# Four fused graph layers, 16 groups of 512 rows: normalised rows turned by DMA instead of on TensorE, loops written out

### What does this kernel compute?

```python
# x: (128, 64, 512) float32, adj: (64, 64)
h = relu(layernorm(x)); x = x + (norm_adj @ (h @ W0) + b0)               # layer 0
h = relu(layernorm(x)); q, k, v = h @ Wq.T, h @ Wk.T, h @ Wv.T           # layer 1
rel = adj.T * (q @ k.T); x = x + (rel / norm(rel, rows)) @ v
h = relu(layernorm(x)); q, k, v = split(h @ w_qkv)                       # layer 2: 8 heads of 64
o = softmax(mask(q @ k.T * s)) @ v @ w_proj + b; x = x + o + layernorm(o) * gamma + beta
h = relu(layernorm(x)); q, k, v = h @ Wq + bq, h @ Wk + bk, h @ Wv + bv  # layer 3: 8 heads of 64
x = x + softmax(q @ k.T * s + mask) @ v
```

### Which lines change?

The normalised rows of layers 1, 2 and 3 are no longer turned on TensorE. ScalarE applies the normalisation twice, once into the float32 tile and once into the high fp16 half of h16; GpSimd (layers 1 and 2) or VectorE (layer 3) subtracts to make the low half; and one transposing DMA per tile turns both halves, 128 rows by 1024 fp16, from h16 into ht_b (layer 1) or ht_a (layers 2 and 3). The values of layer 1 move to v_nat. The low halves of layers 1 and 2 take no PSUM bank any more, and the counts of the banks' jobs shrink with it. The loop over groups 2 to 15 is written out on every engine, and the queue that issues DMAs is written out too. The first two turned softmax tiles of layer 3 (turn_weights) move from the end of a body to the start of the next, between the queries of layer 2, and the orders of the other engines follow.

The core of the diff:

```diff
@@ -77,14 +77,17 @@
         h_b = sb("h_b", [P, 2, D], F32)
         h_a = sb("h_a", [P, 2, D], F32)
-        ht_b_hi, ht_b_lo = (sb(f"ht_b_{s}", [P, NC, ROWS], F16) for s in ("hi", "lo"))
-        ht_a_hi, ht_a_lo = (sb(f"ht_a_{s}", [P, NC, ROWS], F16) for s in ("hi", "lo"))
+
+        h16 = sb("h16", [P, NT, 2, D], F16)
+        ht_b, ht_a = (sb(n, [P, 2 * NC, ROWS], F16) for n in ("ht_b", "ht_a"))
+        ht_b_hi, ht_b_lo = ht_b[:, 0:NC, :], ht_b[:, NC:2 * NC, :]
+        ht_a_hi, ht_a_lo = ht_a[:, 0:NC, :], ht_a[:, NC:2 * NC, :]
         q_hi, q_lo = (sb(f"q_{s}", [P, NJ, NT * B2, P], F16) for s in ("hi", "lo"))
         k_hi, k_lo = (sb(f"k_{s}", [P, NC, ROWS], F16) for s in ("hi", "lo"))
         qb_hi, qb_lo = k_hi, k_lo
-        vb_hi, vb_lo = (sb(f"vb_{s}", [P, NT, D], F16) for s in ("hi", "lo"))
         v_nat = sb("v_nat", [P, NT, 2, D], F16)
+        vb_hi, vb_lo = v_nat[:, :, 0, :], v_nat[:, :, 1, :]
         pt_hi, pt_lo = (sb(f"pt_{s}", [P, 2, H, P], F16) for s in ("hi", "lo"))
...
@@ -181,6 +173,8 @@
         rstd_ready = [sem(f"rstd_ready{i}") for i in range(NL)]
         nbias_ready = [sem(f"nbias_ready{i}") for i in range(4)]
         h_ready = [sem(f"h_ready{i}") for i in range(4)]
+        hl_ready = [None] + [sem(f"hl_ready{i}") for i in range(1, 4)]
+        htb_in, hta_in = ([sem(f"{n}{t}") for t in range(NT)] for n in ("htb_in", "hta_in"))
         xb0_ready = sem("xb0_ready")
...
+            def turn_rows(L, g):
+                for t in range(NT):
+                    sp.wait_ge(hl_ready[L], 4 * g + t + 1)
+                    if L == 2 and g:
+                        sp.wait_ge(p_done, NPJ * (g - 1) + J_V[3] + t + 1)
+                    ht, landed = (ht_b, htb_in) if L == 1 else (ht_a, hta_in)
+                    sp.dma_start_transpose(ht[:, :, t * P:(t + 1) * P], h16[:, t, :, :].rearrange("p s d -> p (s d)"))\
+                      .then_inc(landed[t], 16)
+
+            def load_weights(first_n, last_n):
+                for n in range(first_n, last_n):
+                    name, src, slot = loads[n]
...
             load_rows(0)
+            load_weights(0, 4)
+            turn_rows(1, 0)
+            load_weights(4, len(loads))
             load_rows(1)
-            with sp.Fori(2, GROUPS) as i:
-                load_rows(i)
-                store_rows(i - 2)
-            store_rows(GROUPS - 2)
-            store_rows(GROUPS - 1)
+            turn_rows(2, 0)
+            for i in range(1, GROUPS + 2):
+                if i >= 2:
+                    store_rows(i - 2)
+                if i < GROUPS:
+                    turn_rows(1, i)
+                if i <= GROUPS:
+                    turn_rows(3, i - 1)
+                if i + 1 < GROUPS:
+                    load_rows(i + 1)
+                if i < GROUPS:
+                    turn_rows(2, i)
...
@@ -349,17 +364,11 @@
                 pe.wait_ge(b_lo, NB * g + J_ADJ + t + 1)
                 rows_product(dst, "W0", HT_B, t).then_inc(b_done, 1)
-            def turn1(g, t):
-                dst = b_bank(g, J_T1 + t)
-                pe.wait_ge(h_ready[1], 4 * g + t + 1)
-                for c in range(NC):
-                    mm = pe.transpose(dst[:, c * P:(c + 1) * P], h_b[:, t % 2, c * P:(c + 1) * P], ident[:, :])
-                mm.then_inc(b_done, 1)
-
             def query1(g, c):
                 dst = b_bank(g, J_M1 + c)
                 if c == 0:
-                    pe.wait_ge(b_lo, NB * g + J_T1 + NT)
+                    for t in range(NT):
+                        pe.wait_ge(htb_in[t], 16 * (g + 1))
                 cols_product(dst, "M1", HT_B, c).then_inc(b_done, 1)
             def relation1(g):
...
@@ -406,17 +415,11 @@
                     pe.wait_ge(p_lo, NPJ * g + j - 1)
                 return bank_p[j % 2]
-            def turn(L, g, t):
-                dst = w_bank(w_turned(L, g) + t, t)
-                pe.wait_ge(h_ready[L], 4 * g + t + 1)
-                for c in range(NC):
-                    mm = pe.transpose(dst[:, c * P:(c + 1) * P], h_a[:, t % 2, c * P:(c + 1) * P], ident[:, :])
-                mm.then_inc(w_done, 1)
-
             def query(L, g, c):
                 dst = p_bank(g, J_Q[L] + c)
                 if c == 0:
-                    pe.wait_ge(w_lo_s, w_turned(L, g) + NT)
+                    for t in range(NT):
+                        pe.wait_ge(hta_in[t], rows_in(L, g))
                 cols_product(dst, f"Q{L}", HT_A, c).then_inc(p_done, 1)
...
@@ -479,16 +482,18 @@
                     if a:
                         query(2, ga, t)
                     if p:
-                        attend(3, gp, t)
-                        turn_weights(3, gp, t + 2)
+                        turn_weights(3, gp, t)
                 for t in range(2, 4):
                     if a:
                         query(2, ga, t)
                     if p:
-                        attend(3, gp, t)
+                        attend(3, gp, t - 2)
+                        turn_weights(3, gp, t)
                 for t in range(NT):
                     if a:
                         key(2, ga, t)
+                    if p and t < 2:
+                        attend(3, gp, t + 2)
                     if b:
                         adj0(gb, t)
                 if first:
...
@@ -545,66 +541,38 @@
                     turn_v1()
                     conv_m1()
                 if b:
-                    for t in range(3):
+                    for t in range(NC):
                         query1(gb, t)
-                if a:
-                    turn(3, ga, 0)
-                if b:
-                    query1(gb, 3)
-                if a:
-                    turn(3, ga, 1)
                 if first:
                     conv_v1()
                 if b:
                     value1(gb, 0)
-                if a:
-                    turn(3, ga, 2)
-                if b:
                     relation1(gb)
-                if a:
-                    turn(3, ga, 3)
-                if b:
                     value1(gb, 1)
                     square_sum1(gb)
+                    value1(gb, 2)
+                    value1(gb, 3)
                 if second:
                     conv_all()
-                for t in range(2):
+                for t in range(NT):
                     if a:
                         query(3, ga, t)
                     if b:
-                        value1(gb, t + 2)
-                for t in range(2, 4):
-                    if a:
-                        query(3, ga, t)
-                    if b:
-                        out1(gb, t - 2)
-                for t in range(2):
-                    if a:
+                        out1(gb, t)
+                if a:
+                    for t in range(NC):
                         key(3, ga, t)
-                    if b:
-                        out1(gb, t + 2)
-                if a:
-                    key(3, ga, 2)
-                    key(3, ga, 3)
                     value(3, ga, 0)
                     scores(3, ga, 0)
-                for t in range(1, 4):
-                    if a:
+                    for t in range(1, 4):
                         scores(3, ga, t)
                         value(3, ga, t)
-                    if b:
-                        turn(2, gb, t - 1)
-                if b:
-                    turn(2, gb, 3)
-                if a:
-                    turn_weights(3, ga, 0)
-                    turn_weights(3, ga, 1)
                 if first:
                     set_up_done()
             body(0, None, None)
             body(1, 0, None)
-            with pe.Fori(2, GROUPS) as i:
+            for i in range(2, GROUPS):
                 body(i, i - 1, i - 2)
             body(None, GROUPS - 1, GROUPS - 2)
             body(None, None, GROUPS - 1)
...
@@ -639,25 +607,50 @@
                 act.wait_ge(setup_v, 11)
                 act.wait_ge(blocks_zero, 1)
-            def relu(L, src, h, t, g, free_sem, free_at):
-
+            def relu(L, src, h, t, g):
                 act.wait_ge(nbias_ready[L], 4 * g + t + 1)
-                if counts(free_at):
-                    act.wait_ge(free_sem, free_at)
-                act.activation(h[:, t % 2, :], src[:, t, :], ACT.Relu, bias=nbias[:, L, t:t + 1],
-                               scale=rstd[:, L, t:t + 1]).then_inc(h_ready[L], 1)
+                norm = dict(bias=nbias[:, L, t:t + 1], scale=rstd[:, L, t:t + 1])
+                if L == 0:
+                    act.activation(h[:, t % 2, :], src[:, t, :], ACT.Relu, **norm).then_inc(h_ready[0], 1)
+                else:
+                    act.activation(h[:, t % 2, :], src[:, t, :], ACT.Relu, **norm)
+                    act.activation(h16[:, t, 0, :], src[:, t, :], ACT.Relu, **norm).then_inc(h_ready[L], 1)
             def relu0(g, t):
-                relu(0, x_in, h_b, t, g, b_done, NB * g + (J_T1 + t + 3 - NB if t < 2 else J_ADJ + t - 1))
+                if t >= 2:
```

(202 more changed lines are left out.)

55 lines of the change are left out of this document (4 added, 51 removed).

### Where does the old version spend its time?

How to read it: one execution, slowest core, us unless ns; L and a number is a source line. 1 busy time by engine, 2 the same in 40 slices (tenths; PEclk the granted TensorE clock), 3 DMA queues, 4 the chain that set the end, 5 groups by cost and what they waited for, 6 DMA issues and landing times.

```text
span 2368.3 us, 46182 instructions
## 1 busy us (share of the span) xinstructions
PE 2230.7 (94%) x16753; PEld 1232.3 (52%) x16753; DVE 1674.8 (71%) x2827; ACT 1018.8 (43%) x1649; POOL 952.8 (40%) x1438
## 2 busy tenths in 40 slices
PE   7899999999999999999999999999999999999977
PEld 4455555545555555555545555455555545555534
DVE  4686767767677776676867677776677867767765
ACT  3534434444444434444444344444444444344423
POOL 4253434425343353444434344253433434444332
PEclk9899999999999999999999999999999999999988
DMA  4200000000000100000000000100001000000000
GB/s 165 89 1 24 15 19 20 1 29 9 19 20 1 37 1 19 19 11 27 1 24 15 19 20 1 33 6 19 20 1 37 1 20 19 18 21 1 15 5 18
DMA packets 26410, 49.65 MB, mean 21 GB/s; under 512 B 3520, under 2 KB 3520, under 8 KB 26176
## 3 DMA queue, kind: packets, MB, share of 16 engines
q1 hardware_dynamic: 26176, 46.45, 6.0%
HBM read 29.66 MB, written 16.78 MB: 20 GB/s over the span
## 4 chain that ended last, share of the span: by engine, by line
PE 66%; DVE 19%; issue 9%; ACT 4%; POOL 1%; DVEq 0%; DMA 0%; SPq 0%; ACTq 0%; POOLq 0%
PE bank_p L272 39%; PE bank_b L272 14%; DVE pt_lo L1091 4%; PE bank_s L440 4%; DVE bn L957 4%; PE bank_b L330 2%; DVE q_lo L1049 2%; PE bank_b L374 2%; ACT pt_hi L730 2%; DVE work L1112 2%; DVE x_late L1116 2%; PE bank_w L448 1%; DVE ht_b_lo L971 1%; PE bank_w L413 1%; DVE ht_a_lo L971 1%
## 5 line engine op out<-in xcount | busy, mean ns | idle before, releaser
L1349 POOL TENSOR_SCALAR var_eps<-mean_var 128x1 f32<-128x1 f32 x320 | 78.1, 244 | 885.1 <-DVE mean_var L960 882.1
L272 PE MATMUL bank_p<-ht_a_hi,Q_hi 128*128 128x512 f16 x512 | 207.1, 404 | 48.4 <-issue 30.8
L1367 POOL TENSOR_TENSOR work<-work,row_max 128x512 f32<-128x512 f32 x128 | 133.4, 1042 | 193.9 <-DVE row_max L1078 193.7
L272 PE MATMUL bank_p<-ht_a_lo,Q_hi 128*128 128x512 f16 x512 | 205.9, 402 | 0.0
L272 PE MATMUL bank_p<-ht_a_hi,Q_lo 128*128 128x512 f16 x512 | 205.4, 401 | 0.0
L1091 DVE SCALAR_TENSOR_TENSOR pt_lo<-bank_w,pt_hi 64x512 f16<-64x512 f32 x256 | 176.3, 689 | 41.0 <-ACT pt_hi L730 37.2
L1352 POOL TENSOR_TENSOR rstd<-var_eps,neg_half 128x1 f32<-128x1 f32 x320 | 191.2, 598 | 26.6
L272 PE MATMUL bank_p<-ht_a_hi,K_hi 128*128 128x512 f16 x512 | 194.2, 379 | 4.8 <-DVE q_lo L1049 4.3
L272 PE MATMUL bank_p<-V_hi,ht_a_hi 128*128 128x512 f16 x512 | 194.1, 379 | 0.0
L272 PE MATMUL bank_p<-ht_a_lo,K_hi 128*128 128x512 f16 x512 | 194.0, 379 | 0.0
L272 PE MATMUL bank_p<-ht_a_hi,K_lo 128*128 128x512 f16 x512 | 194.0, 379 | 0.0
(11 more groups left out here) (171 smaller groups left out, 6030.0 us busy)
## 6 DMA issues: line engine op xcount, KB each, us to landing
x_in<-in_x_dram SPq DMA_DIRECT2D x64, 256.0 KB, 2.6
out_dram<-x_late SPq DMA_DIRECT2D x64, 256.0 KB, 2.0
x_mid<-in_L_gnn_weight_dram SPq DMA_DIRECT2D x1, 1024.0 KB, 7.5
x_late<-in_L_gnn_Wq_dram SPq DMA_DIRECT2D x1, 1024.0 KB, 10.8
work<-in_L_gnn_Wk_dram SPq DMA_DIRECT2D x1, 1024.0 KB, 13.0
x_mid<-in_L_gnn_Wv_dram SPq DMA_DIRECT2D x1, 1024.0 KB, 8.1
x_late<-in_L_gnn_w_qkv_dram SPq DMA_DIRECT2D x1, 1024.0 KB, 5.2
work<-in_L_gnn_w_qkv_dram SPq DMA_DIRECT2D x1, 1024.0 KB, 7.5
```

The lines of the kernel that those rows point to most:

```text
L272: mm = pe.matmul(dst, lhs[a], rhs[b], start=(n == 0), stop=(n == 3 * len(pairs) - 1))
L1367: pool.tensor_tensor(heads, heads, row_max[:, t, :].unsqueeze(2).broadcast_to((P, H, N)), ALU.subtract).then_inc(sub_ready[L], 1)
```

### How fast was the old version?

| | |
|---|---|
| time, median of 3 runs | 2370.76 us (2364.77 to 2371.95) |
| profiled execution, span | 2368.3 us |
| TensorE matmuls busy | 2230.7 us, 94% |
| VectorE busy | 1674.8 us, 71% |
| ScalarE busy | 1018.8 us, 43% |
| GpSimd busy | 952.8 us, 40% |
| DMA queue of the data | 46.45 MB, 6.0% of 16 engines' span |
| chain that ended last | PE 66%, DVE 19%, issue 9%, ACT 4%, POOL 1% |

### What happened to the run time?

Run time went up by 1.2%.

The changed kernel takes 2398.3 us (2395.6 to 2402.5), the kernel before 2371.1 us beside it: ratio 1.0124, 95% interval 1.0107 to 1.0142. It is 1.2% slower; the forecast was 2305 us.

A forecast was written before the change was run, and what follows sets the result against it. TensorE, busy 94% of the span, was taken to bound the kernel's middle. 2370.8 - 83 - 8 + 12 + 16 - 10 + 15 gave about 2313, and shrinking waits of the weights' turns 2305 us, range 2240 to 2385.

The forecast's parts named there:

- The layer-1 stretch: Before layer-1 queries: rows pass ScalarE twice, GpSimd and DMA; about 1 us of waiting per group, +16 us.
- The turns: On TensorE's path: 192 tile turns removed at 0.43 us each, 83 us off.
- The group boundary: Between groups: 4 us transfer replaces loop-end issue gap; 14 boundaries 0.6 us shorter (-8), two new 6 us gaps (+12).
- The waits of the turns: On TensorE: waits belonging to the removed tile turns fall away, -10 us.
- The waits of the softmax turns: Weights' turns after pt_lo: their 10 us of waits shrink since they stand later, taking about 2313 to 2305 us.
- Filling and draining: Pipeline's start and end: lengthened by the same chain of rows without other work to hide it, +15 us.
- The strongest way to the other side: Transposing DMA at 7 us: 16 boundaries and each layer-1 query some 3 us more, near 2400 us; slower 0.17.

### Why was the prediction wrong?

The forecast was faster, 2305 us within 2240 to 2385; measured were 2398.3 us, 1.2% slower than before. It said that taking 192 turns off TensorE gives 83 us, that the gap of the loop's end is replaced by about as long a wait for a transposing transfer, and that the longer way of the rows (ScalarE twice, GpSimd, DMA) costs about 1 us a group.

**The main cause.** Two new kinds of waiting on TensorE, at the boundary between groups and in the stretch of layer 1's queries and values, took more time than the turns gave back, and only the written-out loops kept the loss at 27 us. The written-out loops alone took 2288.4 us, 79 us less than the kernel before beside them (ratio 0.9665, 0.9649 to 0.9681). The rest of the change therefore costs 110 us: against the kernel with only the loops written out, it takes 63 us of busy time off TensorE (2203.5 to 2140.6) and adds 170 us of idle time (83 to 253). A run shows a large part of either kind by taking it away. Giving layer 2's turned rows a buffer of their own, so that the transfer no longer waits for layer 3's last value product, gave 65 us. Letting ScalarE read layer 1's query banks before it waits for layer 3's statistics gave another 42 us, to 2291.3 us.

**The layer-1 stretch, forecast at +16 us: this step failed.** The forecast priced only the way of the turned rows to the first layer-1 query, about 1 us a group, and they nearly come in time: TensorE waited for them 1.9 us in all. It did not follow what the added work does to the other work in the queues of ScalarE and GpSimd, and from there to the PSUM banks of the queries and values. TensorE's waits on the low halves of layer 1's queries and values came to 55.7 + 34.0 + 15.1 = 105 us, against 8 us before: 97 us where 16 were forecast. In one body GpSimd's first output addition of layer 2 starts 3.3 us before the first query instead of 8.2 us; layer 3's statistics come late; ScalarE waits for them once for 5.9 us with a full query bank behind it. Changing ScalarE's order there gave 42 us. Other single links gave less: without ScalarE's second pass the kernel took 2369.5 us (29 us less), with one output addition put ahead on GpSimd 2387.9 us (10 us less). With layer 1's low halves moved to VectorE it took 2466.8 us, more than the changed kernel: the waits on the query banks fell by 40 us, but TensorE then waited 60.6 us for layer 1's rows and 27.1 us for the attention's.

**The turns, -83 us: right.** TensorE is busy 2203.5 us with the loops written out and 2123.6 us with the turns gone and both changes above made, 80 us less. VectorE lost 128 subtractions of 0.68 us, 87 us, but its busy time fell by 60 us only, since two kinds of its residual operations grew longer by 28 us in all. GpSimd's 128 subtractions took 1.16 us each, where about 1.3 was forecast.

**The group boundary, -8 and +12 us: about right.** The forecast took 4 us for the transfer with its semaphores, in place of a gap of about the same length at the loop's end, and two gaps more. Measured were 3.0 us from issue to landing and an idle time of 3.26 us in each of 15 bodies, 49 us, where the gaps at the loop's end were 45 us in all. The clock did better than the forecast's dip each time: in the 6 us behind the gap the granted clock was 0.50 to 0.74 in six of the 15 bodies and 1.00 in the other nine, where it was 0.50 to 0.72 behind every gap of the loop. By the runs, removing the loops gave 79 us and the new wait cost 65 us, so the net was -14 us.

**The waits of the turns, -10 us: too much.** In the middle of the kernel the first layer-1 query had waited for the turned rows; that wait and its like went from 6.3 to 3.5 us.

**The waits of the softmax turns were to shrink from 10 us: wrong.** Those on the softmax tiles' low halves grew from 10.0 to 34.5 us. The same turns had also waited 17.1 us for the bank of a turned attention tile, which is gone, so all their waits together went from 27.1 to 34.5 us, 7 us more.

**Filling and draining, +15 us: right.** The last group's layer 3 waits once for 20.2 us for its rows, where the turns before waited 1.31 + 4.53 + 4.59 + 1.46 + 1.50 = 13.4 us. At the start the wait is 12.3 us, where it was 3.7 us. Together that is 15 us more.

These terms account for TensorE's 116 us more of idle time against the kernel before: 97 in the layer-1 stretch, 15 at the ends, 7 at the softmax turns and 4 at the boundary, less 7 in small waits.

**The strongest way to the other side, 2400 us by a transposing transfer of 7 us, met the time by luck and not by its mechanism.** The transfer lands in 3.0 us; a buffer that was still being read and the orders of the queues made the kernel slower. The Trainium skill, Advanced Engine Details and Errata, section X-Bar Transpose (TRN2), says that transposing DMAs on this chip are as fast as regular ones. The trace agrees only roughly: 3.0 us for one from SBUF to SBUF, 2.0 us for a plain store and 2.7 us for a plain load of 256 KB.

The Trainium skill, DMA: Bandwidth & Descriptors, section Rules for kernel authors, advises to issue a DMA early and wait for it late, so that its fixed cost overlaps. The trace agrees: with a buffer that lets the same transfers start sooner, the kernel is 65 us faster.

**What stays open.** With both waits treated the kernel takes 2291.3 us, no less than the written-out loops alone (2288.4 us), though TensorE has 80 us less to do (2123.6 against 2203.5 us busy). It has 83 us more of idle time (166 against 83). By TensorE's waits, 58 us of that are on k_lo and layer 1's values (64 against 6 us), 15 us at the two ends (33 against 18) and 6 us at the softmax turns (36 against 30). So the layer-1 stretch is still the largest part, and the order change removed less than half of its 97 us. One candidate is VectorE's own order, since the wait of 1.34 us behind its residual rows stands unchanged in that run, and with it the residual operations of 1.66 and 1.77 us; another is that the queries and values now follow each other without the turns in between, on the same banks. Neither was tried.

### What carries over to other kernels?

When a step is moved from the busiest engine to others, ask of each of their queues what stands behind the new work, not only whether its own result comes in time: ScalarE, 44% busy, made the busiest engine wait because it stood at one semaphore with a full bank behind it. In an engine's order, put reads that free a bank ahead of work whose inputs come from a long chain. A transfer that replaces on-chip work needs a buffer that is free before its data is ready, or its latency stands in the open once per iteration. And measure parts of a combined change one by one: here a plain rewrite of the loops was worth 3.4%, and the rest hid it.

### What did the runs show of the hardware?

- The loop over 14 bodies on all engines cost 79 us, 5.7 us a body. The trace shows 13 gaps of 3.1 to 4.6 us without an instruction on TensorE, and in the 6 us behind each of them a mean granted clock of 0.50 to 0.72, the 1.2 GHz level for more than half of the time.
- Gaps of one length do not always lower the clock: behind 15 gaps of 3.25 to 3.27 us in the changed kernel the granted clock fell to 0.50 to 0.74 over 6 us in six cases and stayed at 1.00 in nine. What sets the cases apart was not found.
- A transposing DMA of 128 rows by 1024 fp16 from SBUF to SBUF lands in 3.0 to 3.1 us (median). 192 of them took the data queue from 26176 to 228928 packets and from 6.0% to 17.9% of the DMA engines' time; beside them plain loads went from 2.6 to 2.7 us and plain stores stayed at 2.0 us.
- GpSimd needs 1.16 us for the subtraction of 128x512 that VectorE does in 0.69 us.
- In each of 15 bodies two of VectorE's scalar_tensor_tensor operations on 128x512 float32 took 1.66 and 1.77 us in place of 0.75 us, each starting within 0.2 us behind the start of a GpSimd addition of 128x512 float32. None of the 96 short ones starts so (nor any of 126 in the kernel before), but no run changes only that.
